# A cross-attention and expert-routing kernel: V projected three turns ahead, a new order for the head, late normalisation on GpSimd, output bias added tile by tile

### What is the reference?

```python
q = (layernorm(x) @ Wq + bq)          # (8, 112, 16 heads, 16)
k = (ctx @ Wk + bk)                   # (8, 375, 16 heads, 16)
v = (ctx @ Wv + bv)
attn = softmax(einsum("bhqd,bhkd->bhqk", q, k) * 16 ** -0.5)
x = x + tanh(g_xattn) * (einsum("bhqk,bhkd->bhqd", attn, v) @ Wo + bo)

xt = layernorm(x).reshape(896, 256)
probs = softmax(xt @ wg)              # 8 experts
mask = one_hot(argmax(probs)); locations = cumsum(mask) - mask
mask = mask * (locations < 112)
exp_out[e] = W[e] @ tokens_of[e] + b[e]
x = x + tanh(g_ffn) * gate * exp_out[expert, location]
```

### What does the change do?

V of a tile is projected three turns ahead and not one (`AHEAD`), with rings of four context tiles and five V tiles; V of tiles 1 to 3 therefore belongs to the head, and turns 5 and 6 have none. V is kept 17 columns wide, and the product with V uses these 17. The head and turn 0 become one written-out sequence on each engine: scores of tile 0 stand between K, Q and V of tiles 1 to 3. Context tiles 2 and 3 are loaded at the start; gates, output bias and router weights are loaded from ScalarE's queue, which computes the tanh first and also lays the queries of tile 1. All query biases use `bq_rows`. Tiles 3 to 7 are normalised on GpSimd, which also computes `tbo` and adds it to `x` one tile per turn. `split_max` uses a two-operand form. The empty rows that clear `slots` are one row per partition, repeated by the DMA. SP lays tile 2 after the maximum rows of tile 0.

```diff
+CTX_RING = 4
+V_RING = 5
+VW = HD + 1
+AHEAD = 3
...
-K_AT, Q_AT, V_AT = ((4, 5), (0, 1)), ((4, 6), (2, 3)), ((9, 10, 11), (7, 9, 10))
+K_AT, Q_AT, V_AT = (0, 1), (2, 3), (7, 9, 10)
...
-            return (sc[0][0:CK, :] if b == 0 else pj[0:CK, 0, :]).rearrange(
+            return (st[0][0:CK, :] if b <= AHEAD else pj[0:CK, 0, :]).rearrange(
...
-            return (sc[1][0:CK, 0:D] if b == 0 else pj[0:CK, 1, 0:D]).rearrange("p (h d) -> p h d", h=H)
...
+            return (pv[0:CK, 0:D] if b <= AHEAD else pj[0:CK, 1, 0:D]).rearrange(
...
+            sp.dma_start(wk_sb[:, :, 0:128], wk_v[:, :, 0:128]).then_inc(s_wk, 16)
+            load_ctx(0)
+            sp.dma_start(wk_sb[:, :, 128:D], wk_v[:, :, 128:D]).then_inc(s_wk2, 16)
+            sp.dma_start(x_sb[:, 1:3, :], x_rows[:, 1:3, :]).then_inc(s_x12, 16)
+            sp.dma_start(wv_sb[:, :, :], wv.rearrange("c p n -> p c n")).then_inc(s_wv, 16)
+            load_ctx(1)
+            sp.dma_start(x_sb[:, 3:B, :], x_rows[:, 3:B, :]).then_inc(s_xrest, 16)
+            load_ctx(2)
+            load_ctx(3)
+            sp.wait_ge(s_pad, 2)
...
+            sp.wait_ge(s_pad, 3)
+            sp.wait_ge(s_hi, keys_of(1))
+            lay_keys(1, 0)
+            sp.wait_ge(s_mid, keys_of(1))
+            lay_keys(1, 1)
+            sp.wait_ge(s_lo, keys_of(1) - 3)
+            lay_keys(1, 2)
             sp.dma_start(wo_sb[:, :, :], wo).then_inc(s_wo, 16)
...
-                if t == 0:
-                    sp.wait_ge(s_pad, 5)
-                    lay(2)
...
+                    load_ctx(t + CTX_RING)
...
+                if t + 2 < B:
+                    if t == 0:
+                        sp.wait_ge(s_pad, 5)
+                    else:
+                        sp.wait_ge(s_st, UNITS * t)
                     lay(t + 2)
...
-                      .then_inc(s_cleared, 16)
+                    sp.dma_start(slots.rearrange("(e c) d -> c e d", e=E),
+                                 empty[:, :].unsqueeze(1).to_broadcast([CAP, E, ROW])).then_inc(s_cleared, 16)
...
+                if hi <= 3:
+                    pe.wait_ge(s_xn, hi)
+                else:
+                    pe.wait_ge(s_xnp, hi - 3)
...
-                if b < 2:
-                    mm = pe.matmul(at, bq_sb[0:1, cols], ones_row, start=False, stop=True)
-                else:
-
-                    mm = pe.matmul(at, bq_rows[:, cols], ones_b[:, :], start=False, stop=True)
+                if b == 0 and m == 0:
+                    pe.wait_ge(s_bq, 1)
+
+                mm = pe.matmul(at, bq_rows[:, cols], ones_b[:, :], start=False, stop=True)
...
-                    mm = pe.matmul(pv[32 * j:32 * j + 32, g * NQ:(g + 1) * NQ],
-                                   v_sb[0:CK, b % RING, c, 4 * g + j, :],
+                    mm = pe.matmul(pv[32 * j:32 * j + VW, g * NQ:(g + 1) * NQ],
+                                   v_sb[0:CK, b % V_RING, c, 4 * g + j, :],
...
+            pe.wait_ge(s_dconst, 3)
             for n in range(NCH):
                 project_v(0, n)
-            pe.wait_ge(s_cones, 2)
+            turn_xn(1)
             project_k(1, 0)
             project_k(1, 1)
-            pe.wait_ge(s_ve, 2)
-
-            for t in range(B):
+            first_scores(0, 2)
+            pe.wait_ge(s_xnTe, 2)
+            project_q(1, 0)
+            project_q(1, 1)
+            first_scores(2, 3)
+            project_v(1, 0)
+            first_scores(3, 4)
+            project_v(1, 1)
+            first_scores(4, 5)
+            project_v(1, 2)
+            first_scores(5, 6)
+            pe.wait_ge(s_cones, 2)
+            project_k(2, 0)
+            first_scores(6, 7)
+            project_k(2, 1)
+            first_scores(7, 8)
+            project_q(2, 0)
+            project_q(2, 1)
+            first_scores(8, 9)
+            project_v(2, 0)
+            first_scores(9, 10)
+            project_v(2, 1)
+            first_scores(10, 11)
+            project_v(2, 2)
+            first_scores(11, 12)
+            turn_xn(2)
+            project_v(3, 0)
+            first_scores(12, 13)
+            turn_xn(3)
+            project_v(3, 1)
+            first_scores(13, 14)
+            project_v(3, 2)
+            first_scores(14, 16)
+            pe.wait_ge(s_xnTe, 4)
+            turn_max(0)
+
+            for t in range(1, B):
                 if t == 1:
                     pe.wait_ge(s_wo, 16)
                     pe.wait_ge(s_wg, 16)
...
-                    if t + 1 < B:
...
+            for n, g in enumerate((gx, gf)):
+                act.dma_start(gate_sb[:, n:n + 1], g.partition_broadcast(NQ)).then_inc(s_gate, 16)
+            act.dma_start(bo_sb[:, :], bo.partition_broadcast(NQ)).then_inc(s_bo, 16)
+            act.dma_start(wg_sb[:, :, :], wg.rearrange("c p e -> p c e")).then_inc(s_wg, 16)
...
+            act.wait_ge(s_gate, 32)
+            nc.scalar.activation(tanh_sb[:, :], gate_sb[:, :], ACT.Tanh).then_inc(s_tanh, 1)
+            leave_hi_of_first(0)
             leave_xnT(0)
-            leave_hi_of_first(0)
             leave_mid_of_first(0)
             leave_hi_q(0)
             leave_mid_q(0)
+            act.wait_ge(s_pad, 2)
+            act.wait_ge(s_hi, 2)
+            lay_queries(0, 0)
             leave_hi_of_first(1)
-            act.wait_ge(s_pad, 2)
...
             leave_mid_of_first(1)
             leave_v01(0)
             leave_v2(0)
             leave_xnT(1)
             leave_hi_k(1)
             leave_hi_q(1)
-            act.wait_ge(s_gate, 32)
-            nc.scalar.activation(tanh_sb[:, :], gate_sb[:, :], ACT.Tanh).then_inc(s_tanh, 1)
             leave_mid_k(1)
             leave_mid_q(1)
-
-            for t in range(B):
+            act.wait_ge(s_pad, 4)
+            act.wait_ge(s_hi, queries_of(1))
+            lay_queries(1, 0)
+            leave_v01(1)
+            leave_v2(1)
+            act.wait_ge(s_mid, queries_of(1))
+            lay_queries(1, 1)
+            act.wait_ge(s_lo, queries_of(1) - 3)
+            lay_queries(1, 2)
+            leave_hi_k(2)
+            leave_hi_q(2)
+            leave_v01(2)
+            leave_v2(2)
+            leave_mid_k(2)
+            leave_mid_q(2)
+            leave_xnT(2)
+            leave_xnT(3)
+            leave_v01(3)
...
-                nc.vector.tensor_copy(mparts[:, 0, :], nmax[:, :]).then_inc(s_mhi, 1)
+                nc.vector.scalar_tensor_tensor(mparts[:, 0, :], nmax[:, :], 1.0, nmax[:, :],
+                                               ALU.mult, ALU.max).then_inc(s_mhi, 1)
...
+                dve.wait_ge(s_xbo, b + 1)
...
+            nc.vector.memset(pv[:, :], 0.0).then_inc(s_dconst, 1)
...
             dve.wait_ge(s_xrest, 16)
+            take_max(0, 0)
+            take_max(0, 1)
+            rest_of_k(1)
+            rest_of_q(1)
+            take_max(0, 2)
+            take_max(0, 3)
             statistics(3, B)
-
-            for t in range(B):
+            for i in range(4, 10):
+                take_max(0, i)
+            rest_of_k(2)
+            take_max(0, 10)
+            rest_of_q(2)
+            for i in range(11, H):
+                take_max(0, i)
+            split_max(0)
+            leave_max_rows(0)
+
...
-                        rest_of_q(1)
-                    if t == 0 and n == 3:
-                        normalise(2, 3, B)
...
-            pool.wait_ge(s_pad, 2)
-            nc.gpsimd.memset(ctx_sb[96:128, 1:RING, :, :], 1.0).then_inc(s_cones, 1)
-            pool.wait_ge(s_cones, 1)
             link(nc.gpsimd.memset(bq_rows[:, :].bitcast(F32), 0.0))
             nc.gpsimd.memset(ones_b[:, :].bitcast(F32), TWO_ONES).then_inc(s_cones, 1)
+            split_query_bias()
             first_rstd(1, 1, 3)
+            pool.wait_ge(s_pad, 2)
             nc.gpsimd.memset(k6_flat[:, 1, :].bitcast(F32), TWO_ONES).then_inc(s_pad, 1)
+            pool.wait_ge(s_pad, 3)
             nc.gpsimd.memset(q6_flat[:, 1:RING, :].bitcast(F32), 0.0).then_inc(s_pad, 1)
-            first_rstd(2, 3, B)
-            split_query_bias()
+            pool.wait_ge(s_pad, 4)
+            nc.gpsimd.memset(ctx_sb[96:128, 2:CTX_RING, :, :], 1.0).then_inc(s_cones, 1)
+            pool.wait_ge(s_cones, 2)
             lo_k(1)
             lo_q(1)
+            pool.wait_ge(s_pad, 4)
             nc.gpsimd.memset(k6_flat[:, 2, :].bitcast(F32), TWO_ONES).then_inc(s_pad, 1)
-            nc.gpsimd.memset(v_sb[:, :, :, :, HD:32], 1.0).then_inc(s_vones, 1)
+            nc.gpsimd.memset(v_sb[:, :, :, :, HD:VW], 1.0).then_inc(s_vones, 1)
+            first_rstd(2, 3, B)
+            link(nc.gpsimd.tensor_scalar(minus_mean[:, 3:B], mv1[:, 3:B, 0], -1.0, None, ALU.mult))
+            pool.wait_ge(s_rstd, 3)
+            for b in range(3, B):
+                nc.gpsimd.tensor_scalar(xn[:, b, :], x_sb[:, b, :], minus_mean[:, b:b + 1],
+                                        rs1[:, b:b + 1], ALU.add, ALU.mult).then_inc(s_xnp, 1)
+            pool.wait_ge(s_tanh, 1)
+            pool.wait_ge(s_bo, 16)
```

(27 more changed lines are left out.)

183 lines of the change are left out of this document (77 added, 106 removed).

### What did one profiled run look like?

The page is one execution under the profiler, slowest core; times in us unless marked ns, Lnnn a source line. Parts: engine busy times, 40 slices in busy tenths (PEclk is TensorE's granted clock), DMA queues, the critical chain, the costliest instruction groups (busy, mean ns, idle before and its releaser), DMA issues.

```text
span 212.4 us, 4545 instructions
## 1 busy us (share of the span) xinstructions
PE 180.8 (85%) x1754; PEld 132.9 (63%) x1754; DVE 138.6 (65%) x325; ACT 80.8 (38%) x174; POOL 78.3 (37%) x96
## 2 busy tenths in 40 slices
PE   0899879288994999999999999898687859689993
PEld 0567535155782788788788787676375655448751
DVE  6124897982876588588588588649759612566463
ACT  2213323211671268268258258551273513112100
POOL 7302998560056002982601601600602550004640
PEclk9999969976997999999999999999999969999999
DMA  5946376672000844672664670569310526610201
GB/s 181 249 109 158 91 157 178 141 196 56 0 3 1 205 97 147 145 210 86 133 168 142 144 216 27 134 193 303 101 40 1 173 71 163 189 37 9 82 27 40
DMA packets 26477, 25.51 MB, mean 120 GB/s; under 512 B 9613, under 2 KB 24857, under 8 KB 26456
## 3 DMA queue, kind: packets, MB, share of 16 engines
q1 hardware_dynamic: 24754, 22.60, 40.7%
q0 software_dynamic: 864, 2.07, 3.2%
q10 hardware_dynamic: 838, 0.55, 0.8%
HBM read 8.36 MB, written 5.06 MB: 63 GB/s over the span
## 4 chain that ended last, share of the span: by engine, by line
PE 74%; DVE 16%; DMA 3%; issue 2%; ACT 2%; POOL 0%; SPq 0%; DVEq 0%; POOLq 0%
PE pj L436 12%; PE pv L514 10%; PE sT L499 9%; PE sc L471 9%; PE pj L457 9%; DVE nmax L955 5%; PE sc L695 4%; PE misc L528 4%; DMA ctx_sb<-in_ctxT 3%; PE pj L679 3%; PE pj L445 3%; DVE xn L918 2%; PE sc L457 2%; PE sT L695 2%; DVE mparts L962 1%
## 5 line engine op out<-in xcount | busy, mean ns | idle before, releaser
L955 DVE TENSOR_REDUCE nmax<-sc 112x1 f32<-112x375 f32 x128 | 67.1, 542 | 28.3 <-PE sc L471 25.7
L793 ACT ACTIVATE prob<-sT 125x448 f32<-125x448 f32 x96 | 49.9, 544 | 60.0 <-PE sT L499 59.6
L471 PE MATMUL sc<-k,q 126*112 126x375 bf16 x128 | 41.5, 342 | 9.8 <-DVE nmax L955 9.1
L499 PEld LDWEIGHTS sT<-q,k 128*125 128x125 bf16 x384 | 32.1, 139 | 8.0 <-issue 3.1
L1226 POOL TENSOR_SCALAR ve<-mv 112x1 f32<-112x1 f32 (+2 forms) x11 | 2.7, 249 | 91.2 <-DVE mv L1024 78.4
L499 PE MATMUL sT<-q,k 128*125 128x112 bf16 x384 | 35.0, 225 | 0.9 <-ACT prob L793 0.7
L436 PE MATMUL pj<-ctx_sb,wk_sb 128*128 128x375 f32 x64 | 29.3, 592 | 6.8 <-DMA ctx_sb<-in_ctxT 6.8
L471 PEld LDWEIGHTS sc<-k,q 126*112 126x112 bf16 x128 | 16.4, 132 | 18.9 <-DVE nmax L955 15.2
L457 PE MATMUL pj<-wv_sb,ctx_sb 128*125 128x256 f32 x84 | 23.2, 408 | 0.0
L514 PE MATMUL pv<-prob,v_sb 125*32 125x112 f32 x768 | 22.7, 269 | 0.0
L436 PEld LDWEIGHTS pj<-ctx_sb,wk_sb 128*128 128x128 f32 x64 | 14.3, 233 | 13.2 <-issue 8.4
(11 more groups left out here) (148 smaller groups left out, 243.2 us busy)
## 6 DMA issues: line engine op xcount, KB each, us to landing
k<-parts_k SPq DMA_DIRECT2D x42, 187.5 KB, 2.9
q<-parts_q SPq DMA_DIRECT2D x45, 56.0 KB, 2.4
ctx_sb<-in_ctxT SPq DMA_DIRECT2D x8, 281.2 KB, 3.8
wT_sb<-in_wT SPq DMA_DIRECT2D x8, 256.0 KB, 3.1
slots<-xin SPq DMA_DIRECT2D x1, 1799.0 KB, 8.2
k<-parts_k SPq DMA_DIRECT2D x12, 93.8 KB, 2.3
xin<-slots SPq DMA_DIRECT2D x8, 112.9 KB, 2.2
xin<-slots SPq DMA_DIRECT2D x8, 112.0 KB, 2.2
```

The source lines that it names most:

```text
L471: pe.matmul(sc[i % 2][0:NQ, 0:NK], q6[0:MAXROW, b % RING, h, :], k6[0:MAXROW, b % RING, h, :], start=True, stop=True).then_inc(s_sc, 1)
L499: mm = pe.matmul(st[n % 2][0:CK, j * NQ:(j + 1) * NQ], k6[:, b % RING, h, c * CK:(c + 1) * CK], q6[:, b % RING, h, :], start=True, stop=True)
L793: nc.scalar.activation(prob[0:CK, n, :], st[n % 2][0:CK, 0:4 * NQ], ACT.Exp, scale=SCALE).then_inc(s_p, 1)
L955: nc.vector.tensor_reduce(nmax[:, h:h + 1], sc[i % 2][0:NQ, 0:NK], axis=AX.X, op=ALU.max, negate=True).then_inc(s_max, 1)
```

### How fast was the old version?

| what | value |
|---|---|
| runs, us | 213.04, 215.04, 216.35 (median 215.04) |
| span of the profiled execution | 212.4 us |
| TensorE busy | 180.8 us, 85% |
| VectorE busy | 138.6 us, 65% |
| ScalarE busy | 80.8 us, 38% |
| GpSimd busy | 78.3 us, 37% |

### What did the forecast say?

TensorE fills full turns of 16.1 us, but waits ahead of turn 3 can be saved: head 4.8, turn 1 5.0, turn 2 1.1, turns 5 and 6 0.8, overlaps 0.3, together 12.0 off 215.04: 203.0 us, range 198.5 to 208.5.

### Faster or slower?

New time over old: 0.965, so faster.

The changed kernel takes **207.0 us** (median of 4 runs, 206.22 to 207.72) against 214.04 (212.92 to 216.35) for the kernel before in the same session: ratio 0.965, 95% interval 0.958 to 0.972. Run again later it took 204.9 against 215.34, ratio 0.955 (0.941 to 0.969). The forecast was 203.0 with a range of 198.5 to 208.5: the right side and inside the range, with the time 4.0 us above the forecast in the first session and 1.9 in the second. The profiled execution (206.22 us) spans 204.5 us; I had put 200.4.

The account below looks back on a forecast made before the run.

Parts of the forecast that it names:

- First score at 21.8: Head: the first score matmul comes at about 21.8 us, as before, so the gain isn't there.
- a delay of 2 or 3 us: SP's ring: contexts 2 and 3 (0.56 MB) go ahead of the first key rows; the 2 or 3 us delay is covered.
- signs of being wrong: First score after 24, TensorE at lower clock between 22 and 40, or turn 1's last `turn_max` gap reaching 3 us.
- From there to `turn_max` 0: Head after the first score: sixteen scores among V, K and Q, GpSimd normalisations and the split, with `turn_max` at 41.6.
- The head together: Up to tile 0's `turn_max`: it comes at 41.6, 4.8 us earlier than 46.4, bounds 4.1 and 5.4.
- Turns 1 and 2: Turn 1 loses a context wait, a held CAST and slow K work, net 5.0 us; turn 2 a slow K half, 1.1.
- Turns 5 and 6: They lose V6 and V7, 2.6 us each of TensorE, but VectorE sets the pace: 0.8 gained, bounds 0 and 5.2.
- rival C: The late turns give all of V back, and narrower weights 1 us: 197.6 us; chance 10%.
- D: Product with V: 17-column blocks no longer run side by side in four column groups, 47 us more, 250; chance 4%.
- rival A: Head starts late: ScalarE waits for gates, query 0 for its bias split; all behind moves by 2.3: 205.3; chance 13%.
- B: Head's end stays at 46.4; only turns 1 and 2 and the end gain, about 7.2: 207.8 us; chance 10%.
- E: The change only moves stalls, within 4 us: 211 to 216 us; chance 5%.

Follow-up runs that it names:

- e10: The kernel before, unchanged, run once more for a third trace: single run of 215.19 us.
- e1: Changed kernel with context tiles 2 and 3 loaded behind tile 0's first rows, not at the start: 200.41 us, with 213.67 for the kernel before.
- e6: The changed kernel run again, unedited: 204.9 us.
- e4: Changed kernel with tile 7's transposed scores moved into the wait for tile 6's second normalisation (`xn2`): 203.08 us.
- e7: Changed kernel with the plain copy put back in `split_max`: 207.11 us, beside 204.9 for the changed kernel.
- e8: Changed kernel with the five late GpSimd normalisations subtracting the mean, not adding the negated mean: 204.97 us.
- e2: Changed kernel with V matmuls computed again as unread filler in turns 5 and 6: 205.01 us.
- e11: Changed kernel with context tiles 2 and 3 loaded behind the first rows, run again: 200.76 us, ratio 0.936 to the kernel before.
- e12: Changed kernel with contexts 2 and 3 loaded later and tile 7's scores in the `xn2` wait, second run: 199.25 us, with 216.25 for the kernel before.
- e5: Changed kernel with contexts 2 and 3 loaded later and tile 7's scores in the `xn2` wait: 201.02 us, ratio 0.936 to the kernel before.
- e9: The kernel before, unchanged, run once more for a second trace: single run of 217.47 us.
- e3: Kernel before with only the two-operand form in `split_max`: 211.39 us, against 213.67 for the kernel before.

### Why was the prediction right, and where it was off?

**First score at 21.8, with "a delay of 2 or 3 us" on SP's ring "covered": this step failed.** The rows landed 7.21 us after their issue, not 4 or 5, and they were wanted earlier than I thought. 21.8 was read from one execution, in which TensorE ran the head at the lower level; in e10 the same kernel has its first score at 17.86, and in e1 the changed one at 17.82. So the cover was 4 us smaller in such an execution. Two of the prediction's own signs of being wrong were seen: in the first trace of after TensorE drops to the lower level between 22 and 40 (from 23.25 to 26.75), and in e6 the first score comes after 24. The wait is 4.25, 2.64 and 3.16 us in after, e4 and e7, 1.88 and 0.84 in e6 and e8, and none in e2. With the contexts later, `turn_max` 0 comes at 37.4 on the mean of four traces, against 40.7 of five with the change's order (after, e2, e4, e6, e7): **3.2 us** that the change gave away. It gives away most where the head runs at the higher level (query half 0.67): 40.4 in after, e4 and e7 against 36.9 in e1, e11 and e12. At the lower level (1.17) it is 41.1 in e2 and e6 against 39.2 in e5.

**From there to `turn_max` 0, 19.8 us forecast: 18.2 to 18.3** in e2, e4, e6 and e7 (19.7 in the first trace of after, with its slow thirds of V; 18.2 to 18.8 with the contexts later). The difference is a price of GpSimd. I took 1.235 us a normalisation from a subtraction, had TensorE wait 0.7 for it and the split held for 0.6; the change adds a negated mean, and that takes 0.55. With the subtraction (e8) I would have been right to within 0.7, and it confirms both of my consequences. The head together: 41.6 forecast, 42.3 measured in the first trace, and that this is so close is luck. K1 was done 3.5 us before the forecast first score, because the clock rose early; the wait took 4.25; the slow matmuls behind it took 1.4; the cheaper normalisation gave 1.5 back. Against the mean of before's three traces (46.0) the mean 40.7 is a gain of 5.3, 4.8 forecast. No run takes the parts of the new head (order, normalisation on GpSimd, bias by tile) apart, so which of them gives how much of it stays open.

**Turns 1 and 2.** 5.0 and 1.1 forecast, 5.4 and 1.4 in the two profiled executions. The split took 0.35 us in turn 1 and the wait for the maximum rows 0.55, not 1.0. But the first trace of before has a spell of low clock in turn 1 that e9 and e10 haven't: turn 1 is 18.6 and 18.5 us in these and not 20.1, and the K half behind the context wait takes 1.53 us and not 2.34. Averaged over three traces of before, `turn_max` 0 to 2 is 36.4 us, and 30.6 after: 5.8, where I had 6.1. Most of it comes from one line of the change: with the two-operand split alone (e3) the stretch is already 31.3 us.

**Turns 5 and 6.** 0.8 forecast with VectorE as the bound, 1.25 by e2 and 1.4 by the traces (`turn_max` 2 to projection: 65.98 and 64.61). The mechanism is right, the size a little low; rival C, which gave all of V back, is out. So is D: 768 records of 17 columns are busy for 22.6 us, as 768 of 32 were for 22.7. Of rival A a part is true (the gates land at 9.24, and the first query half starts 1.1 us later than before), but behind it stands the longer wait for the rows, so in the first trace it costs nothing by itself. With the contexts later nothing stands behind it, and it shows: in e12 the first query half starts 0.8 us later than in e1 (10.68 and 9.87), and the first score too (18.63 and 17.82). B and E are out with `turn_max` 0 at 42.3.

**What had no term.** I took everything behind turn 6 as unchanged. It was not: with V gone TensorE idles 1.63 us ahead of the projection, and the clock falls. Ahead of `lmax` a drop is seen in eight of nine traces without V's thirds (not in e8), and in one of five with V or the filler there (e3). From projection to `lmax` the nine take 10.3 us on the mean (9.05 to 10.81), the five 9.2 (8.97 to 10.03): **1.1 us** of the 1.25 to 1.4 that turns 5 and 6 gave is lost again. By these counts the idle spell brings the drop on more often; it isn't certain either way. The other 2.6 us of the tail, `lmax` to end, lie within what the kernel before shows from one execution to the next (53.8 to 58.0), so I put them down to chance.

In the profiled execution the 4.1 us between the forecast span (200.4) and the measured one (204.5) are then 1.7 for the drop behind turn 6 and 2.6 for the longer stretch of low clock behind `xn2`, less 0.2 won ahead of them. The 4.0 between the times flatter the forecast. I subtracted 12.0 from a median of 215.04; with a fourth run the median of the kernel before is 214.04, the same sum gives 202.0, and the measured gain is 7.0 of 12.0. That the high base made up for 1.0 of the miss is luck; in the later session the gain was 10.4. The wait in the head is no part of the difference only because the early clock and the cheaper normalisation paid for most of it. The last term of the sum, 0.3 for small overlaps, has no row, and no run shows it by itself. What stays open is why the clock rises near 10 us in some executions and later in others, and why the same wait is followed by 3 or by 10 us of the lower level.
